# Two graph attention layers: VectorE's first low parts moved ahead of its preparation, and one TensorE product moved ahead of the spread

## The edit

In VectorE's loop `first_low` of item i now comes ahead of `prepare` of item i+2; before, it came behind it and behind the register loads of the base offsets. In TensorE's loop `spread` of item i+2 now stands behind the first chunk's three product matmuls; before, it stood ahead of them and ahead of their wait for the low parts. Nothing is added or left out, and both layers run the same code.

```diff
@@ vector
             for p in range(2):
                 i = e.snap(it * 2 + p)
+                first_low(i, p)
                 prepare(i + 2, it + 1, p)
                 base = [base[1] if p else base_of(e, i + 1), base_of(e, i + 2)]
-                first_low(i, p)
                 softmax_exponents(i + 2, it + 1, p, base[1])
                 combine(i + 1, 1 - p, base[0])
                 softmax_weights(i + 2, p, base[1])
@@ tensor
                 turn_alpha(i + 1)
-                spread(i + 2)
                 e.wait_ge(S["first_ready"], i + 2)
                 e.wait_ge(S["h0_taken"], i + 1)
                 c0, c1 = BANKS[0] if first else (0, D)
                 out = h0[:, 0:c1 - c0]
                 early = (0, 1, 2) if first else (0, 1)
-                product(out, p, early, c0, c1)
+                product(out, p, early[:1], c0, c1)
+                spread(i + 2)
+                product(out, p, early[1:], c0, c1)
                 aggregate(i + 1, 1 - p)
```

## What the kernel has to compute

```python
def gat_conv(x, src, dst, W, a_src, a_dst, bias):
    h = (x @ W).reshape(n, H, C)                       # H = 4 heads of C = 256
    al_s = jnp.einsum('nhc,hc->nh', h, a_src)
    al_d = jnp.einsum('nhc,hc->nh', h, a_dst)
    e = jax.nn.leaky_relu(al_s[src] + al_d[dst], NEG_SLOPE)
    emax = jax.ops.segment_max(e, dst, num_segments=n)
    w = jnp.exp(e - emax[dst])
    denom = jax.ops.segment_sum(w, dst, num_segments=n)
    alpha = w / denom[dst]
    out = jax.ops.segment_sum(h[src] * alpha[:, :, None], dst, num_segments=n)
    return out.reshape(n, H * C) + bias
...
h = jax.nn.relu(gat_conv(h0, src, dst, W1, a_src1, a_dst1, b1))
h = jax.nn.relu(gat_conv(h, src, dst, W2, a_src2, a_dst2, b2))
return h @ Wfc + bfc
```

## The kernel as it stood

| | before |
|---|---|
| time, median of 3 runs (lowest to highest) | 4229.07 us (4228.64 to 4229.33) |
| profiled execution: its own time, its span | 4231.41 us, 4229.8 us |
| TensorE (PE) busy in the span | 3826.6 us, 90% |
| VectorE (DVE) busy | 2493.7 us, 59% |
| ScalarE (ACT) busy | 2018.7 us, 48% |
| GpSimd (POOL) busy | 1184.5 us, 28% |
| a stretch of layer 2 (2800 to 2900 us): PE, DVE, ACT, POOL busy | 88.75, 75.21, 63.33, 34.17 us of 100 |

### One profiled run, no edit

How to read it: one execution, slowest core, us unless ns; L and a number is a source line. 1 busy time by engine, 2 the same in 40 slices (tenths; PEclk the granted TensorE clock), 3 DMA queues, 4 the chain that set the end, 5 groups by cost and what they waited for, 6 DMA issues and landing times. The chain is left out here.

```text
span 4229.8 us, 77769 instructions
## 1 busy us (share of the span) xinstructions
PE 3826.6 (90%) x21060; PEld 3223.8 (76%) x21060; DVE 2493.7 (59%) x7396; ACT 2018.7 (48%) x5055; POOL 1184.5 (28%) x1524
## 2 busy tenths in 40 slices
PE   2799999999929999999999688888886999999997
PEld 1699999999829999999999566666664667777775
DVE  9544444444375555555555477777774766676665
ACT  0455555555424444444444466666662444444442
POOL 0333320000042222222222233333332444444442
PEclk9999999999959999999999899999997999999998
DMA  1132332222222222222222223222224332323321
GB/s 61 58 110 100 103 110 102 103 107 102 95 78 89 83 86 84 86 86 84 90 81 88 84 95 97 96 97 96 95 93 123 110 110 100 126 103 110 109 100 39
DMA packets 224389, 398.44 MB, mean 94 GB/s; under 512 B 32794, under 2 KB 114842, under 8 KB 224314
## 3 DMA queue, kind: packets, MB, share of 16 engines
q1 hardware_dynamic: 177306, 271.66, 18.8%
q10 hardware_dynamic: 25184, 84.56, 5.1%
q0 software_dynamic: 21824, 41.50, 3.3%
HBM read 253.23 MB, written 167.66 MB: 100 GB/s over the span
## 5 line engine op out<-in xcount | busy, mean ns | idle before, releaser
L1215 PE MATMUL ps_h<-w_next,features_t_parts 128*128 128x346 f32 (+2 forms) x7680 | 1519.0, 347 | 73.6 <-DVE features_t_parts L1096 73.6
L1215 PEld LDWEIGHTS ps_h<-w_next,features_t_parts 128*128 128x128 f32 x7680 | 1246.7, 189 | 199.6 <-issue 89.6
L1024 ACT ACTIVATE features_t<-ps_t,bias_c 128x128 f32<-128x128 f32 x1296 | 369.5, 368 | 339.8 <-PE ps_t L1209 333.1
L968 POOL TENSOR_TENSOR features_t_parts<-features_t,features_t_parts 128x512 fp32r<-128x512 f32 x160 | 206.4, 1290 | 1014.6 <-ACT features_t_parts L1031 1014.6
L683 PE MATMUL ps_h<-w,x_norm_t 128*128 128x346 f32 x2844 | 467.0, 322 | 1.6 <-DVE x_norm_t L611 1.6
L683 PEld LDWEIGHTS ps_h<-w,x_norm_t 128*128 128x128 f32 x2844 | 458.4, 190 | 8.7 <-issue 1.9
L1010 ACT ACTIVATE weights_steep<-ps_b,exponent_shifts 128x64 f32<-128x64 f32 x656 | 214.7, 327 | 408.7 <-DVE exponents L1116 408.7
L1141 DVE SCALAR_TENSOR_TENSOR state<-state,base_scale,ps_a 128x256 f32<-128x256 f32 x648 | 267.9, 476 | 44.0 <-PE ps_a L1201 44.0
L1859 PE MATMUL ps_rot<-g_xn_t,wq 128*128 128x512 f32 x960 | 259.0, 423 | 27.6 <-DVE g_q L1690 15.1
L1103 DVE TENSOR_REDUCE edge_max<-ps_b 128x4 f32<-128x256 f32 x164 | 69.2, 422 | 331.1 <-PE ps_b L1185 331.1
L1859 PEld LDWEIGHTS ps_rot<-g_xn_t,wq 128*128 128x128 f32 x960 | 189.0, 202 | 76.2 <-DVE g_q L1690 17.2
(11 more groups left out here) (343 smaller groups left out, 6319.2 us busy)
## 6 DMA issues: line engine op xcount, KB each, us to landing
state<-h_table SPq DMA_DIRECT2D x166, 520.0 KB, 3.5
h_table<-next_rows SPq DMA_DIRECT2D x80, 520.0 KB, 2.7
h_table<-h_rows ACTq DMA_DIRECT2D x79, 520.0 KB, 2.7
g_xn_t<-x_norm_t_parts SPq DMA_DIRECT2D x80, 512.0 KB, 6.1
x_norm_t_parts<-x_norm_t ACTq DMA_DIRECT2D x79, 512.0 KB, 3.5
gnn_out<-next_rows SPq DMA_DIRECT2D x80, 256.0 KB, 2.0
x_rows<-in_x_dram SPq DMA_DIRECT2D x78, 256.0 KB, 2.6
g_x_sum<-in_x_dram SPq DMA_DIRECT2D x39, 512.0 KB, 3.8
```

Of the source, the lines that this page charges most:

```text
L968: e.tensor_tensor(ft[:, p, 1, D:HC], ff[:, 1, :], ft[:, p, 0, D:HC].bitcast(f32), ALU.subtract).then_inc(S["second_ready"], 1)
L1024: last = e.activation(ff[:, j, b * P:(b + 1) * P], pst[:, b * P:(b + 1) * P], ACT.Relu, bias=bcol[:, 4 * j + b:4 * j + b + 1])
L1215: last = e.matmul(out, ft[:, p, a, k * P:(k + 1) * P], w[:, b, k, c0:c1], start=(k == 0 and n == 0), stop=(k == KH - 1 and n == 2))
```

## Timing with the edit

Faster: a run takes 1.1% less time than it did.

The changed kernel takes 4180.42 us (median of 4 runs, 4179.15 to 4184.69) against 4229.2 us before (4 runs): a ratio of 0.9886, 95% interval 0.9871 to 0.9901, or 48.8 us less. The forecast was 4203 us in a range of 4172 to 4226: the direction and the range held, the gain was nearly twice the one that was forecast.

The account below looks back on a forecast made before the run. The prediction took TensorE's idle place in layer 2, then the chain from spread to combine and turn, as the bound. About 0.7 us a pair over 38 pairs, some 26 us, gave 4203 us, range 4172 to 4226 us.

Parts of the forecast that it names:

- Layer 1 has nothing to save: Layer 1: TensorE has no gap in the stretch shown, so the change can save nothing there.
- The feared late combine: Layer 1: spread half a microsecond later; if combine misses the turn by 0.5 us in 80 items, about 4243 us; slower 0.13.
- TensorE's wait for the low parts (71.9 us) leaves: Layer 2, between spread and first product: nearly all of the 71.9 us in 76 waits leaves this place.
- Most of it comes back as a wait for combine: Layer 2: of the 1.87 us a pair of TensorE's idle time, most returns as a wait for combine.
- VectorE's small copy ahead of the exponents (L1106) is held by GpSimd and ends where it did: Layer 2, first item: the 0.95 us copy seems held by GpSimd, not the spread, and ends where it does now.
- The turn of a pair's second item stays where it was: Layer 2, second item: the chain behind the spread puts the turn at 2817.3, as now; perhaps 0.1 us lost.
- The first product must fill the time of VectorE's preparation: Layer 2: with the low parts first, the first product fills TensorE's time while VectorE prepares.
- 0.7 us saved a pair of items, 26 us in all: Layer 2: 0.8 us saved in the first item, perhaps 0.1 us lost in the second, over 38 pairs.

## Afterwards

### Why the prediction was right in direction and too small in size

The main cause of the gain: before, an item of layer 2 lasted as long as a ring that ran through GpSimd's gather, from the edge sums over the gather (4.2 us from the end of the sums in the item read until the rows were used), VectorE's preparation, register loads and low parts to the first products and the next sums. Its links are 9.6 us long on average, as long as an item. The change takes the low parts, and with them the products and the sums, out of the place behind the gather. Moving the low parts alone, with TensorE's order as it was, gave 42 of the 49 us (4188.03 against 4230.21 us); and starting the gather 0.27 us earlier gained 25 us in the old order (4204.88 against 4230.21 us), of which about 6 us are long items at a fallen clock that it no longer had, and nothing in the new one (4179.7 us). In the old order three edits moved the item at full clock by somewhat less than they changed the ring: the gather 0.27 us earlier by -0.20 us, the spread's 0.24 us put into the ring by +0.18 us, and 0.71 us of register loads taken out of it by -0.64 us.

- **Layer 1 has nothing to save: right.** TensorE is busy for all of a 100 us stretch before and after, and for all of the 1050 us from 1300 to 2350 us; the layer's stores span 1105.7 us before and 1104.2 us after. The feared late combine did not come.
- **TensorE's wait for the low parts (71.9 us) leaves: right.** No such wait is left.
- **Most of it comes back as a wait for combine, in which VectorE adds the sums to the tile: right in kind, too large in size.** It is 33.4 us in 78 waits, 0.43 us each, under half of the 71.9 us.
- **VectorE's small copy ahead of the exponents (L1106) is held by GpSimd and ends where it did: right.** It ends within 0.04 us of GpSimd's subtraction of the second low parts in all 78 items, and that ends 6.45 us behind the turn of the tile (2765.86 to 2772.31), where it ended 6.42 us behind it before (2798.22 to 2804.64). With that subtraction cut to 4 columns the changed kernel took 4136.4 instead of 4180.42 us and the wait for combine was gone, so the held copy is what paces an item after the change.
- **The turn of a pair's second item stays where it was: nearly right, by luck.** The forecast went on by 5.4 us from 2811.9 us, where the spread ended before, though it also has the spread end 1.1 us later. This is the spread's second matmul before:

```profile
2811.62 0.28 PE L1185 MATMUL ps_b<-minus_diag,edge_not_node 128*128 128x256 f32 x1
```

  It ended 3.68 us behind the turn (2808.22 to 2811.90), and the next turn came 5.36 us later. After the change it ends 4.64 us behind the turn (2765.86 to 2770.50), and the next turn comes 4.48 us later. A later spread and a shorter chain nearly cancel; the forecast had neither in its sum.
- **The first product must fill the time of VectorE's preparation: of little worth.** With the low parts moved alone, TensorE stood idle for 0.68 us ahead of the spread, and the item was 9.172 us instead of 9.120 us, some 4 us in 79 items; the intervals of the two times overlap. The spread moved behind the first product alone costs time: 4269.53 against 4229.12 us.
- **What came out too small is the sum: 0.7 us saved a pair of items, 26 us in all.** Measured are 2 x (9.667 - 9.120) = 1.09 us a pair and 43.2 us in layer 2. The forecast read before's pace from one pair, whose turns of the tile (2798.22 and 2817.26) lay 19.04 us apart, and so it puts the pair after at 18.34 us. But 76 items of before last 9.586 us on average, or 19.17 us a pair. The pair read was a short one: its gathers took 3.02 and 2.91 us from their start to the preparation, against 3.08 us on average (2.83 to 3.51), and the ring passes a late landing on. The other three items lasted 11.74 us; TensorE's clock fell in them. After the change every pair takes 18.24 us, 0.1 us less than forecast. So the missing 17 us are about 6.5 us of fallen clock (3 x 2.15 us), 5 us of longer mean pairs (0.13 x 39.5), 4 us of a shorter pair after, and 1 us for one and a half pairs more than the 38 that were counted.
- **What the prediction left out is the gather.** It looked at what TensorE waited for and asked where the idle time would go. VectorE's own wait ahead of the preparation stood in the trace (0.52 us in the very item that it read, 46.3 us in all), and following it back would have closed the ring.

The change is not the best use of its own idea. With the low parts moved ahead of the register loads alone, still behind the preparation, and the spread left in its place, the kernel took 4166.97 us against 4180.42 us: the ring loses the 1.42 us a pair of the loads, and the preparation does not have to stand behind 0.69 us of low parts.

### What to carry to other kernels

When an engine waits in a loop, follow the wait back until the chain meets itself one turn earlier; where every link of that ring is waited for, its length, and not the idle time of the busiest engine, is the time of a turn. What leaves the ring is the gain, down to the next ring or to the busiest engine's own work (here 9.12 and 8.56 us an item, against 9.6 us). Read the pace before from many turns (first and last store over the count), not from one pair, and count the slow turns apart. In an engine's program, put what others wait for ahead of its own register loads: here that alone was worth 63 us (4166.97 against 4230.21 us).

### What the runs showed of the hardware that was not expected

- TensorE's granted clock fell behind short idle times. In the kernel before, behind a wait of 1.38 us, it was about half, the 1.2 GHz level, for some 3.5 us, and six product matmuls took 2.68 us instead of 1.66 us. A row of its timeline and its windows:

```profile
2456.00 2.68 PE L1215 MATMUL ps_h<-w_next,features_t_parts 128*128 128x512 f32 x6 [1.38 <-DVE features_t_parts L1096]
```

```profile
2446.00:2456.00 10.00, 8.44 (x45) 6.05 (x44) 7.33 (x26) 6.46 (x22) 3.72 (x6) 1.00 0.28 95
2456.00:2459.50 3.50, 3.50 (x10) 2.43 (x12) 1.73 (x10) 1.49 (x8) 0.99 (x1) 0.54 0.19 75
```

  Most waits of that length passed without it: it made 3 long items of 79 in the kernel before, about 2.15 us each. With the spread moved behind the first product alone, where the waits reached 2.2 us, there were 16. In layer 2 of the changed kernel and of the five others there was none. What decides which wait it follows is not shown.

- A VectorE instruction on 4 columns can be held until GpSimd's two-input subtraction of 512 columns beside it ends: after the change the copy L1106 took 1.23 us, and 0.17 us once the subtraction was cut to 4 columns. It is not the copy alone. In the kernel with the low parts moved ahead of the register loads only, it also hit an instruction with two inputs:

```profile
2808.11 1.27 POOL L968 TENSOR_TENSOR features_t_parts<-features_t,features_t_parts 128x512 fp32r<-128x512 f32 x1 [4.08 <-ACT features_t_parts L1031]
2808.18 1.22 DVE L1108 TENSOR_TENSOR state<-edge_max,state 128x4 f32<-128x4 f32 x1
```

  With the low parts alone moved ahead of the preparation, the maximum, which reads PSUM, ran beside the same subtraction in its usual 0.43 us:

```profile
2804.17 1.29 POOL L968 TENSOR_TENSOR features_t_parts<-features_t,features_t_parts 128x512 fp32r<-128x512 f32 x1 [3.61 <-ACT features_t_parts L1031]
2804.19 0.43 DVE L1103 TENSOR_REDUCE edge_max<-ps_b 128x4 f32<-128x256 f32 x1 [1.12 <-PE ps_b L1185]
```

  The Trainium skill's page "GPSIMD Engine Reference" (section Key points) says that GpSimd shares its interfaces to SBUF with VectorE and that they contend when VectorE's instruction runs in a two-port mode or has two SBUF inputs. The instruction with two inputs agrees (1.22 us), and so does the maximum, which has one input, from PSUM (0.43 us). The held copy (1.23 us) has one input; whether it runs in a two-port mode no row here shows.
